# The end of a two-layer attention kernel in a written-out order, with the last group as two units

## What was changed

The common steps end at n = 55. From there each engine has its remaining work as a written list of calls. The old blocks of `step` have become functions of a unit `w`: a unit is a group up to M, and the last group is two units of two batches each, 7 and 8, with tiles sliced in half and PSUM banks of their own for Wo, for the query and for the output projection. The selections of K, M and L alternate between `ps_l` and half of `ps_a` (free, since the maxima are done), and the second layer's products of L go to a zero-padded value tile that is no longer needed, so that they do not wait for M's. Each half of the last group is stored alone. Of the last three groups the squares of x1 and their sum are one ScalarE operation for each batch (`accum_out`) for M and L, in place of a GpSimd product and a VectorE sum; K's sum stays on VectorE, its product on GpSimd. All else computes what it did. The core of the diff:

```diff
-    FIRST, LAST = -16, 8 * NG + 20
-    assert S == P and D == P and B % GROUP == 0 and NG >= 4
+    FIRST, END = -16, 8 * NG - 8
+    J, K, M, L = NG - 4, NG - 3, NG - 2, NG - 1
+    assert S == P and D == P and B % GROUP == 0 and NG >= 6 and NG % 2 == 0
...
-        prodv = prod[:, :, :, :].rearrange("p b (j h) d -> p b j (h d)", j=3)
+        prod_last = vpad[NG % 2][:, :, :, :].rearrange("p b h c -> p (b h c)")[:, 0:GROUP * 3 * P].rearrange("p (b c d) -> p b c d", b=GROUP, d=HD)
...
-        def select_bank(i, which):
-            return (ps_s, ps_tok)[which] if i % 2 else ps_l
+        def select_bank(b, which):
+            if b >= GROUP * K:
+                return ps_a[:, 512:1024] if b % 2 else ps_l[:, :]
+            return ((ps_s, ps_tok)[which] if b % 2 else ps_l)[:, :]
+
+        def unit(w):
+            return (w, slice(0, GROUP)) if w < L else (L, slice(2 * (w - L), 2 * (w - L) + 2))
+
+        def before(w):
+            return min(w, L)
+
+        def tokens(w):
+            return slice(S * unit(w)[1].start, S * unit(w)[1].stop)
+
+        def size(w):
+            return GROUP if w < L else 2
+
+        def wo_bank(w):
+            return (ps_tok if w < M or w > L else ps_prep if w == M else ps_a)[:, 0:P * size(w)]
+
+        def q1_bank(w):
+            return (ps_prep if w <= M else ps_a if w == L else ps_tok)[:, 0:P * size(w)]
+
+        def o1_bank(w):
+            return (ps_s if w <= M else ps_a if w == L else ps_prep)[:, 0:P * size(w)]
+
+        def products(w):
+            return prod[:, :, :, :] if w < L else prod_last
+
+        def products_v(w):
+            return products(w).rearrange("p b (j h) d -> p b j (h d)", j=3)
+
+        def batches(w):
+            g, some = unit(w)
+            return range(GROUP * g + some.start, GROUP * g + some.stop)
 
         def pair_bank(j):
             return ps_tok if j % 2 else ps_s
+
+        def max_row_bank(j):
+            return ps_l if j < NP - 1 else ps_a
 
         def is_group(g):
...
-            for n in range(FIRST, LAST):
+                    store(G - 3)
+
+            def store(w):
+                g, some = unit(w)
+                sp.wait_ge(out_ok, w + 1)
+                sp.dma_start(rows_of(out, g)[:, some, :], outg[g % 2][:, some, :]).then_inc(out_stored[g % 2], 16)
+
+            for n in range(FIRST, END):
                 step(n)
+            max_rows(NP - 1)
+            load_xres(L)
+            load_idx(L)
+            store(J)
+            store(K)
+            store(M)
+            store(L)
+            store(L + 1)
             for p in range(2):
-                sp.wait_ge(out_stored[p], 16 * (NG // 2))
+                sp.wait_ge(out_stored[p], 16 * (NG // 2 + (p == L % 2)))
 
         @block.gpsimd
         def _(pool):
...
                 step(n)
+            residual_kv(L, 0)
+            residual_kv(L, 1)
+            residual_input(M)
+            third_onehot(M)
+            low_kv(L, 0)
+            low_kv(L, 1)
+            residual_input(L)
+            least(K)
+            denominator(K)
+            weights(K)
+            scales(M)
+            sum_v(2 * K)
+            sum_v(2 * K + 1)
+            affine(M)
+            scales(L)
+            third_onehot(L)
+            least(M)
+            affine(L)
+            scales(L + 1)
+            denominator(M)
+            least(L)
+            weights(M)
+            affine(L + 1)
+            denominator(L)
+            sum_v(2 * M)
+            least(L + 1)
+            weights(L)
+            sum_v(2 * M + 1)
+            denominator(L + 1)
+            weights(L + 1)
+            sum_v(2 * L)
+            sum_v(2 * L + 1)
 
         @block.tensor
         def _(pe):
...
-                g = j // 2
-                pe.wait_ge(v_ok, g + 1)
-                pe.wait_ge(exp_ok, 4 * (j + 1))
-                if j % 2 == 0:
+                for i in range(2):
+                    last = values_of(2 * j + i)
+                last.then_inc(pv_ps, 1)
+
+            def values_of(b):
+                g, j, i = b // GROUP, b // 2, b % 2
+                if i == 0:
+                    pe.wait_ge(v_ok, g + 1)
+                pe.wait_ge(exp_ok, 2 * (b + 1) if b >= B - 2 else 4 * (j + 1))
+                if i:
+                    pass
+                elif b >= B - 2:
+                    pe.wait_ge(on_ok, j - 1)
+                elif j % 2 == 0:
                     pe.wait_ge(kvf_ok, 2)
                     need(pe, prodk_ok, GROUP * (g - 1))
                 else:
...
-                    last = nc.tensor.transpose(dst[:, P * i:P * (i + 1)], src[:, i, :], ident[:, :])
+            def transpose(bank, src, some):
+                for i in range(some.start, some.stop):
+                    last = nc.tensor.transpose(bank[:, P * (i - some.start):P * (i - some.start + 1)], src[:, i, :], ident[:, :])
                 return last
 
-            def project4(dst, srcT, w):
-                for i in range(GROUP):
-                    last = nc.tensor.matmul(dst[:, P * i:P * (i + 1)], srcT[:, P * i:P * (i + 1)], w, start=True, stop=True)
+            def project(bank, srcT, at, weight):
+                for i in range((at.stop - at.start) // P):
+                    last = nc.tensor.matmul(bank[:, P * i:P * (i + 1)], srcT[:, at.start + P * i:at.start + P * (i + 1)], weight, start=True, stop=True)
                 return last
+
+            def turn_on(w):
+                pe.wait_ge(on_ok, 2 * (w + 1) if w < L else w + L + 1)
+                transpose(wo_bank(w), on, unit(w)[1]).then_inc(onT_ps, 1)
+
+            def project_wo(w):
+                pe.wait_ge(onT_ok, w + 1)
+                project(wo_bank(w), onT, tokens(w), woT).then_inc(wo_ps, 1)
+
+            def turn_tn(w):
+                pe.wait_ge(tn_ok, w + 1)
+                if w < M:
+                    need(pe, kvf_ok, min(2 * (w + 3) - 1, 2 * NG))
+                    need(pe, q1_ok, w)
+                transpose(q1_bank(w), tn, unit(w)[1]).then_inc(tT_ps, 1)
+
+            def project_q1(w):
...
+                            pe.wait_ge(c0_ok, 1)
+                    else:
+                        pe.wait_ge(prodk_ok, b - 1)
                 select(b, 0).then_inc(selk_ps, 1)
 
             def select_v(b):
                 g, i = b // GROUP, b % GROUP
-                if i == 0:
-                    pe.wait_ge(prodk_ok, GROUP * (g + 1))
-                    need(pe, m_ok, min(2 * (g + 2) + 3, NP))
-                elif i == 1:
-                    pe.wait_ge(y_ok, min(g + 2, NG))
-                else:
-                    pe.wait_ge(prodv_ok, b - 1)
+                if g < K:
+                    if i == 0:
+                        pe.wait_ge(prodk_ok, GROUP * (g + 1))
+                        need(pe, m_ok, min(2 * (g + 2) + 3, NP))
+                    elif i == 1:
+                        pe.wait_ge(y_ok, min(g + 2, NG))
+                    else:
+                        pe.wait_ge(prodv_ok, b - 1)
                 select(b, 1).then_inc(selv_ps, 1)
 
             def step(n):
...
+
+            for n in range(FIRST, END):
                 step(n)
+            n, k, m, l = END, GROUP * K, GROUP * M, GROUP * L
+            pe.wait_ge(a_max, 2 * B)
+            scores_kq(n)
+            values(2 * M + 1)
+            scores_kq(n + 1)
+            select_k(k)
+            select_k(k + 1)
+            max_rows(NP - 1)
+            to_tokens(2 * M + 1)
+            pe.wait_ge(prodk_ok, k + 1)
+            select_k(k + 2)
+            scores_kq(n + 2)
+            pe.wait_ge(prodk_ok, k + 2)
+            select_k(k + 3)
+            pe.wait_ge(on_ok, 2 * M + 1)
+            turn_o1(J)
+            pe.wait_ge(q1_ok, K + 1)
+            turn_on(M)
+            scores_kq(n + 3)
+            project_wo1(J)
+            project_wo(M)
+            scores_kq(n + 4)
+            pe.wait_ge(out_ok, J + 1)
+            values(2 * L)
+            scores_kq(n + 5)
+            pe.wait_ge(prodk_ok, k + 3)
+            select_v(k)
+            to_tokens(2 * L)
+            pe.wait_ge(prodk_ok, k + 4)
+            select_v(k + 1)
+            scores_kq(n + 6)
+            pe.wait_ge(m_ok, NP)
+            turn_on(L)
+            values_of(GROUP * L + 2)
+            pe.wait_ge(prodv_ok, k + 1)
+            select_v(k + 2)
+            pe.wait_ge(prodv_ok, k + 2)
+            select_v(k + 3)
+            scores_kq(n + 7)
+            project_wo(L)
+            pe.wait_ge(prodv_ok, k + 3)
+            select_k(m)
+            turn_tn(M)
+            values_of(GROUP * L + 3).then_inc(pv_ps, 1)
+            pe.wait_ge(on_ok, 2 * L + 1)
+            turn_o1(K)
+            project_q1(M)
+            to_tokens(2 * L + 1)
+            project_wo1(K)
+            turn_on(L + 1)
+            pe.wait_ge(prodv_ok, k + 4)
+            select_k(m + 1)
+            pe.wait_ge(prodk_ok, m + 1)
+            select_k(m + 2)
+            project_wo(L + 1)
+            pe.wait_ge(prodk_ok, m + 2)
+            select_k(m + 3)
```

(228 more changed lines are left out.)

326 lines of the change are left out of this document (158 added, 168 removed).

## What the kernel has to compute

```python
# layer 0: softmax attention over ctx, residual, layer norm
q, k, v = x @ Wq.T + bq, ctx @ Wk.T + bk, ctx @ Wv.T + bv      # split into 16 heads
p = softmax(where(mask == 0, -1e9, q k^T / sqrt(8)))
y = (p v) @ Wo.T + bo + x
x1 = (y - mean(y)) / sqrt(var(y) + 1e-5) * ln_gamma + ln_beta
# layer 1: each token looks at positions idx-1, idx, idx+1 of ctx
q1 = rmsnorm(x1, gamma_q) @ Wq1.T
k1, v1 = rmsnorm(ctx, gamma_kv) @ Wk1.T, rmsnorm(ctx, gamma_kv) @ Wv1.T
w = where(|pos - idx| <= 1, relu(q1 k1^T / sqrt(8))**2, 0)
out = x1 + ((w / max(sum(w), 1e-6)) v1) @ Wo1.T
```

## Where the time went without the edit

| | |
|---|---|
| median of three runs | 283.58 us (283.56 to 284.47) |
| the profiled execution | 285.76 us, its span 284.0 us |
| mean granted clock of TensorE | 0.915 |
| busy PE / DVE / ACT / POOL | 213.9 / 199.0 / 175.3 / 191.3 us |

### Profiler output for the unedited kernel

The page is one execution under the profiler, slowest core; times in us unless marked ns, Lnnn a source line. Parts: engine busy times, 40 slices in busy tenths (PEclk is TensorE's granted clock), DMA queues, the critical chain, the costliest instruction groups (busy, mean ns, idle before and its releaser), DMA issues.

```text
span 284.0 us, 8076 instructions
## 1 busy us (share of the span) xinstructions
PE 213.9 (75%) x3170; PEld 169.0 (59%) x3170; DVE 199.0 (70%) x325; ACT 175.3 (62%) x356; POOL 191.3 (67%) x257
## 2 busy tenths in 40 slices
PE   3518469779679969997999799877967968746634
PEld 1107235547557956776687668766956757635623
DVE  7823966376567987897889788987895775844640
ACT  2234636969895996698769867984894765031000
POOL 8992227336776939985998599669738959368050
PEclk9999656999979999999999999999999999957755
DMA  6499334545453633364245424311110300100101
GB/s 174 135 244 215 109 98 115 152 134 156 132 134 78 189 83 89 98 203 132 51 127 156 133 60 121 110 37 29 33 44 2 104 13 3 37 0 2 38 1 37
DMA packets 33004, 27.05 MB, mean 95 GB/s; under 512 B 3158, under 2 KB 30662, under 8 KB 32966
## 3 DMA queue, kind: packets, MB, share of 16 engines
q1 hardware_dynamic: 31094, 24.96, 31.9%
q10 hardware_dynamic: 1872, 1.58, 2.5%
HBM read 11.51 MB, written 2.12 MB: 48 GB/s over the span
## 4 chain that ended last, share of the span: by engine, by line
POOL 39%; issue 20%; PE 14%; DVE 13%; ACT 6%; DMA 3%; SPq 3%; POOLq 1%; DVEq 0%; ACTq 0%
DVE negm L944 5%; POOL o L493 4%; POOL kv L429 3%; POOL onehot L517 3%; POOL x L506 3%; POOL tg L503 3%; POOL kvf L425 3%; DVE prod L978 3%; POOL xb L447 3%; POOL tg L511 3%; PE ps_prep L602 2%; POOL rstd L477 2%; DMA xres<-in_x_dram 2%; DMA keepb<-keep_scr 2%; POOL wn L486 1%
## 5 line engine op out<-in xcount | busy, mean ns | idle before, releaser
L944 DVE TENSOR_REDUCE negm<-ps_a 128x8 f32<-128x1024 f32 x60 | 73.2, 1220 | 27.1 <-PE ps_a L559 27.1
L829 ACT ACTIVATE probs<-ps_b 128x1024 f32<-128x1024 f32 x64 | 65.2, 1019 | 17.9 <-PE ps_b L539 17.6
L539 PE MATMUL ps_b<-qst,kst 64*128 64x128 bf16 x512 | 26.3, 224 | 4.3 <-ACT probs L829 2.5
L663 PE MATMUL ps_l<-kv,onehot 128*128 128x128 bf16 x288 | 23.3, 231 | 7.8 <-DVE prod L978 7.1
L559 PE MATMUL ps_a<-kst,qst 62*128 62x128 bf16 x480 | 24.9, 225 | 2.6 <-DVE negm L944 2.6
L663 PEld LDWEIGHTS ps_l<-kv,onehot 128*128 128x128 bf16 x288 | 19.8, 104 | 10.0 <-DVE prod L978 8.5
L539 PEld LDWEIGHTS ps_b<-qst,kst 64*128 64x128 bf16 x512 | 15.0, 96 | 13.9 <-issue 7.2
L493 POOL TENSOR_TENSOR o<-prod 128x256 f32<-128x256 f32 x16 | 11.8, 735 | 15.0 <-DVE prod L978 15.0
L909 ACT ACTIVATE tn<-xb,nmr,rstd 128x128 f32<-128x128 f32 x32 | 13.2, 481 | 10.5 <-POOL nmr L480 9.3
L559 PEld LDWEIGHTS ps_a<-kst,qst 62*128 62x128 bf16 x480 | 16.8, 99 | 4.3 <-DVE negm L944 2.6
L584 PE MATMUL ps_prep<-xT,wqk 128*128 128x512 f32 x16 | 12.4, 868 | 8.7 <-DMA wqk<-in_w_qk_dram 4.7
(11 more groups left out here) (133 smaller groups left out, 595.0 us busy)
## 6 DMA issues: line engine op xcount, KB each, us to landing
qst<-q SPq DMA_DIRECT2D x48, 128.0 KB, 2.4
kst<-k SPq DMA_DIRECT2D x36, 128.0 KB
xT<-in_xT_dram SPq DMA_DIRECT2D x8, 256.0 KB, 3.3
cT<-in_ctxT_dram SPq DMA_DIRECT2D x8, 256.0 KB, 2.9
cg<-in_ctx_dram SPq DMA_DIRECT2D x8, 256.0 KB, 4.4
xres<-in_x_dram SPq DMA_DIRECT2D x8, 256.0 KB, 4.7
out_dram<-outg SPq DMA_DIRECT2D x8, 256.0 KB, 2.8
kst<-k ACTq DMA_DIRECT2D x12, 128.0 KB
```

What stands on the lines that cost most here:

```text
L539: last = nc.tensor.matmul(ps_b[:, 512 * e + (t % 4) * P:512 * e + (t % 4 + 1) * P], kst[p][rows, t, at:at + S], qst[p][rows, t, at:at + S] ...
L663: last = nc.tensor.matmul(bank[:, P * j:P * (j + 1)], onehot[g % 2][:, j, S * i:S * (i + 1)], kv1[:, b % (4 * GROUP), t, P * which:P * (wh ...
L829: act.activation(probs[b % 3][:, 1024 * c:1024 * (c + 1)], ps_b[:, :], ACT.Exp, scale=SCALE).then_inc(exp_ok, 1)
L944: nc.vector.tensor_reduce(negm[j % 2][:, b % 2, :, 4 * c:4 * c + 4], max_bank(i)[:, :].rearrange("p (e t k) -> p e t k", e=2, t=4), AX.X, ...
```

## Timing with the edit

New time over old: 0.9439, so faster.

The changed kernel takes 268.78 us (median of four runs, 266.70 to 269.79) against 283.81 us: the medians differ by 15.0 us. The ratio of the runs is 0.9439, with a 95% interval of 0.9395 to 0.9483, and by it the gain is 15.9 us of 283.8. The profiled execution has a span of 268.0 us where that of before had 284.0 us. The forecast was 269.5 us with a range of 264 to 275 us.

A forecast was written before the change was run, and what follows sets the result against it. A chain over four engines was taken to bound the tail: 240 us plus VectorE's 21.7 and about 2 for splits gives 263.7; 3.5 for the end and 2.8 for the store make 270 us. Predicted 269.5 us, between 264 and 275.

The forecast's parts named there:

- no engine bounds the end, but a chain over four engines does: After the last exponentials at 237.0 us, 47 us follow with no engine full; each group's chain goes through four engines.
- what is left is close to VectorE's own work: From 240 us on, once the chains of M and L interleave, about VectorE's 21.7 us of work remains.
- the forecast had room for 2: Idle time left in VectorE's order in the tail may add 2 us.
- The forecast sum: 240 us, plus VectorE's 21.7 us, plus about 2 us for split operations, gives 263.7 us; the end brings 270 us.
- work is drawn in front of 240 us: Work moved ahead of 240 us, where VectorE has gaps too, may give back as much as idle time adds, 2 us.
- The split costs 2 us: Operations in the tail that are split add about 2 us to VectorE's 21.7 us.
- 3.5 us from VectorE's last product to the last addition, for two batches: Transposition, copy, projection and addition behind VectorE's last product: 6.3 us for four batches, estimated 3.5 us for two.
- The store: At the very end, the store takes the 2.8 us that remain in the span.
- the squares come off VectorE and GpSimd, neither of which was full: Two additions leave VectorE and two products GpSimd; on ScalarE, busy 5.4 us of the last 44, squares cost nothing.
- The clock: TensorE's clock is granted at 0.5 to 0.7 for the last 36 us, so part of its 23.9 us is slow.
- the way to 285 us: Fixed orders block on late items, gaps drag the clock to 0.5, extra operations eat the overlap; slower had chance 0.03.

## Review

### Why the prediction was right in its time, and where a step of it missed

**The main cause.** The change makes the kernel 15.0 us faster by the medians (268.78 against 283.81 us) and 15.9 us by the ratio, because VectorE waits less while the last groups run out. Between the last maximum of the first layer and the last addition to the output VectorE was idle 28.0 us before and is idle 15.1 us after; that is 13.0 of the 16.3 us by which this stretch got shorter. The other 3.4 us are less busy time of VectorE.

What took the waits away is the written-out order and the two halves of the last group together. The stretch was 65.3 us before; 57.9 us with the order and the banks alone, the last group in one unit and the squares as before (277.8 us for the kernel); 51.2 us with the halves as well (271.7 us); and 48.9 us with the squares on ScalarE too (268.8 us). So in this sequence the order and the banks give 7.4 us, the halves 6.7 us and the squares 2.2 us; by the ratios of the times it is 7.2, 5.8 and 2.9 us. The halves gain in two ways. They shorten each hop (ScalarE's copy of the query takes 0.39 us for two batches and 0.60 us for four), and the first half starts early: with one unit of four batches the query of the last group is ready at 256.5 us, and 18.2 us follow to the last addition; with halves the queries are ready at 248.9 and 253.2 us, and 12.5 us follow the second. And they give the order something to put into the waits: with the halves kept, but the second layers one after the other, the stretch is 4.1 us longer, 3.7 of it idle time of VectorE. All this with the squares on ScalarE: one unit 58.4 us, halves in sequence 53.0 us, halves that overlap 48.9 us.

**Point by point:**

- *That no engine bounds the end, but a chain over four engines does.* Right. Of the 65.3 us VectorE was busy 37.2 and TensorE 43.1 us, part of that at a low clock.
- *That what is left is close to VectorE's own work.* Right in the main. From 240 us to the end of its last product VectorE is busy 17.8 of 21.2 us, so 3.4 us of idle time are left, where the forecast had room for 2. The forecast sum had 23.7 us there (21.7 us of work and 2 us for what is split), and that is 2.5 us too much. It counts the last addition, 0.7 us, twice, here and in the end behind the last product; it does not take off the two sums of squares that leave VectorE, 1.4 us; and work is drawn in front of 240 us, where VectorE was busy 5.7 us from 232 us on and had been busy 4.1 us. The forecast set this last against the idle time, but left it out of the sum.
- *The split costs 2 us.* Too much by 0.8 us: with the squares as before in both kernels, the halves raised VectorE's busy time from 34.5 to 35.7 us, so by 1.2 us.
- *3.5 us from VectorE's last product to the last addition, for two batches.* It is 4.5 us (261.19 to 265.67 us). The forecast named transposition, copy, projection and addition, and left out what stands ahead of them: GpSimd's two sums of the products. They are made for two batches at a time in either kernel and so do not get shorter, and here they also wait until GpSimd is done with the first half's. The timeline of GpSimd, and then TensorE's last two projections:

```profile
261.52 0.73 POOL L571 TENSOR_TENSOR o<-vpad 128x256 f32<-128x256 f32 x1
262.33 0.72 POOL L573 TENSOR_TENSOR o<-o,vpad 128x256 f32<-128x256 f32 x1
```

```profile
262.60 0.71 PE L768 MATMUL ps_a<-wrest,o1T 128*128 128x128 f32 x4 [0.47 <-ACT o1T L1143]
264.02 1.19 PE L768 MATMUL ps_prep<-wrest,o1T 128*128 128x128 f32 x4 [0.47 <-ACT o1T L1143]
```

  From VectorE's last product to the end of the sums it takes 1.9 us of the 4.5. And the last projection took 1.19 us at a low clock (0.51 in the last 4 us), where the one before it, of the same size, took 0.71 us. The store took 2.3 us and not 2.8. So terms that were too small by 1.0 us and too large by 0.5 and 2.5 us gave a sum of 270 us for a span of 268.0 us; that the forecast of 269.5 us lies 0.7 us from the measured median is in part luck.
- *That the squares come off VectorE and GpSimd, neither of which was full, with no term for it in the sum.* This is the step that missed. Read on the kernel before, both had room. But the change fills them: VectorE is busy 7.9 of 8 us from 248 to 256 us and GpSimd 7.6 of 8 us from 240 to 248 us. With the squares alone put back on these two engines the kernel took 271.7 us, 2.9 us more, 1.85 us of it by the traces plain busy time of VectorE. With one unit, where VectorE has idle time, the same move made no difference that can be measured (277.8 and 279.1 us). That ScalarE has the time for them was right.
- *The clock.* The prediction took it for a consequence of gaps, and had gaps and a clock of 0.5 as the way to 285 us. The clock went the other way, 1.00 in each window from 232 to 264 us. But it is not the main cause: with small matmuls in TensorE's gaps, whose results nobody reads, the old kernel has a clock of 1.00 as well and takes 281.7 us, 3.1 us less by the ratio and 4.2 us by its trace. It has a larger part in what the halves give. The same matmuls in the kernel with one unit gave 3.5 us by the medians, 2.4 us by the ratios and 5.1 us by the traces, so between a quarter and a half of the difference to the changed kernel (10.0 us by the ratios, 9.5 us by the traces); 6.9 us of it by the medians and 4.4 us by the traces remain at a clock of 1.00. In the windows from 248 us on, the kernel before started 30 to 41 matmuls in each, at a clock of 0.50 to 0.71 (0.50 is the lower level, 1.2 GHz, all the time); the changed kernel started 56 to 176 in each window of 8 us from 232 to 264 us, at 1.00. The Trainium skill, "TensorE: Matmul & The Clock Gate", Part 1, says that a gate lets half or all of the 2.4 GHz clock through, by how busy TensorE has been. By that rule the denser order brings the clock back by itself, and the traces agree with it.

**What stays open.** The 7.4 us of the order and the banks were not parted further; no run had the new order with the old banks. Little of them can be the clock's, which was 0.84 in that stretch and 0.81 before. Nor was one unit run in another order: with one unit, TensorE's projection of the last group's query stood ahead of the value selection that VectorE waited for, 2.2 us. The kernel with the second layers in sequence was 5.6 us slower by its median and 4.1 us by its trace, which is of its fastest execution (271.98 us); its times spread over 3.8 us, so the trace, which leaves the steady part out, says more.

### What to carry to other kernels

Here the steady pattern of a pipelined kernel was a poor order for its last three groups. To find what can be had in such a place, list the waits of the engine with the most work there, cut the last group in two, and place the next unit's independent work into each wait. Price the moves of small operations between engines against the busy shares that the new order will have, not those of the old trace: the same move of the squares was worth nothing that can be measured with one unit, and 2.9 us with halves. When a clock falls in the sparse part, fill the gaps with unread matmuls once, in the old kernel and in the nearest rival: it takes a few lines, and shows how much of a gain the clock can explain (3.1 us of 15.9 in one, 2.4 to 5.1 us of 10 in the other).

### What the hardware showed that was not expected

VectorE's busy time fell by 3.4 us, though only two of the sums that left it, 0.69 us each, account for 1.4 us of it. One-hot comparisons account for 2.3 us more, and what is split takes some of the two back. The timeline of VectorE before:

```profile
236.15 0.70 DVE L1078 TENSOR_SCALAR onehot<-idxb,pos 128x512 bf16<-128x512 bf16 x1
236.76 1.44 DVE L1079 TENSOR_SCALAR onehot<-idxb,pos 128x512 bf16<-128x512 bf16 x1
```

The timeline of GpSimd before, at the first two:

```profile
235.41 1.28 POOL L503 TENSOR_TENSOR tg<-tn,rows_bc 128x512 f32<-128x512 f32 x1
236.77 1.28 POOL L506 TENSOR_TENSOR x<-tg,rows_bc 128x512 f32<-128x512 f32 x1
```

And VectorE after, the same operation:

```profile
236.84 0.34 DVE L1400 TENSOR_SCALAR onehot<-idxb,pos 128x512 bf16<-128x512 bf16 x1
```

A comparison that takes 0.34 us elsewhere took 0.70 and 1.44 us where GpSimd was at a product or a sum of two tensors, and each ended about 0.15 us after GpSimd's operation did (236.85 and 236.69; 238.20 and 238.05 us). In the stretch the six comparisons sum to 4.86 us before and 2.52 us after, 2.3 us less. The last three start, in the written-out order, at 236.84, 239.18 and 240.02 us, when GpSimd's next product or sum has not begun yet or the one under way is 0.1 us from its end. Not every operation of GpSimd holds them up. One comparison after the change stands inside a comparison that GpSimd itself makes, and still takes 0.34 us (timelines of GpSimd and of VectorE, after):

```profile
221.34 1.58 POOL L589 TENSOR_SCALAR onehot<-idxb,pos 128x512 bf16<-128x512 bf16 x1
```

```profile
222.00 0.34 DVE L1400 TENSOR_SCALAR onehot<-idxb,pos 128x512 bf16<-128x512 bf16 x1
```

The Trainium skill, "SBUF — State Buffer", "Who interferes with whom", says that GpSimd's ports are VectorE's second pair and that one of the two holds them alone for an instruction. The times beside GpSimd's products and sums agree with it; the one beside GpSimd's comparison does not, and what sets it apart no run shows. The lines view has the other side: squaring the scores of a half took 582 ns in the changed kernel, beside GpSimd's work, and 258 ns where the second layers ran in sequence and GpSimd was waiting (first after, then in sequence):

```profile
L1359 DVE SCALAR_TENSOR_TENSOR w<-s 128x96 f32<-128x96 f32 x2 | 1.2, 582 | 0.0
```

```profile
L1359 DVE SCALAR_TENSOR_TENSOR w<-s 128x96 f32<-128x96 f32 x2 | 0.5, 258 | 0.1
```

So VectorE's busy time in a full stretch holds some waiting for GpSimd, and an order that moves such operations apart shortens it.
